# Cross-attention and a mixture of experts: batch 2's gate, rank and scatters beside the first tiles, attention maxima one batch ahead, fewer dummy transposes

## The diff under test

PLAN is ordered anew. T:b, and with it the maxima R of a batch, come earlier against the S steps of the batch before; K:2, KE:2, SE:2 and all of D:2 stand in the tiles' part, and the last scatters of batch 1 (D:1,6 and D:1,7) come ahead of SE:2. O:3,0 and O:3,1 come ahead of step L:-1. Six low parts are on GpSimd (LP:0, 1, 2, 3, 5, 7), two on VectorE, where there were three and five. FILL holds 14 dummy transposes at four steps, where it had 106; the 24 of WARM at the start stay. The buffer ysb of the scattered results has its own memory, not that of xb[:, 2]. Every TensorE step that follows L:-1 takes PSUM bank 2, where before those were batch 3's last steps.

```diff
--- before.py
+++ after.py
@@ -36,7 +36,7 @@
 BEFORE = 5
 STAGED = 4
 WARM = 24
-FILL = {("X", 0): 14, ("P", 0): 6, ("Q", 0): 8, ("R", 0): 1, ("T", 0): 6, ("T", 1): 6, ("T", 2): 6, ("A", 2): 12, ("Y", 2): 20, ("K", 1): 12}
+FILL = {("R", 0, 3, 2): 6, ("T", 0): 2, ("R", 1, 1, 0): 4, ("O", 2, 0): 2}
 
 PHASE_AT = (0, 8, 16, TILES)
 PHASE_BATCHES = (2, 3, 4)
@@ -47,55 +47,55 @@
 YR = 4
 
 PLAN = """
-M:0 R1:0 N:0 KP:0 KP:1 KP:2 KP:3 X:0 KB:0 KB:1 P:0 M:1
-KB:2 KB:3 VP:0 R1:1 Q:0,0 Q:0,1 Q:0,2 R:0,0,0 N:1 R:0,0,1 R:0,0,2 R:0,0,3
-R:0,1,0 R:0,1,1 R:0,1,2 KL:1 R:0,1,3 R:0,2,0 R:0,2,1 R:0,2,2 Q:0,3 KL:2 X:1 P:1
-R:0,2,3 R:0,3,0 R:0,3,1 R:0,3,2 R:0,3,3 Q:1,0 T:0 M:2 KL:3 Q:1,1 R:1,0,0 R:1,0,1
-R:1,0,2 XB:0 R:1,0,3 VC:0 Q:1,2 Q:1,3 XB:1
-S:0,0 R:1,1,0 R:1,1,1 R:1,1,2
-S:0,1 R1:2 N:2 X:2
-S:0,2
-S:0,3 R:1,1,3 R:1,2,0 E:0 V:0,0 R:1,2,1 R:1,2,2 R:1,2,3
-S:0,4 R:1,3,0 XB:2 R:1,3,1 P:2 V:0,1 R:1,3,2 R:1,3,3
-S:0,5 O:0,0
-S:0,6
-S:0,7 T:1 E:1 Q:2,0 V:0,2 LD:0 V:0,3 Q:2,1 Q:2,2 LP:1 M:3 R:2,0,0 R1:3 E:2
-S:1,0 E:3
-S:1,1 R:2,0,1 R:2,0,2 LP:2 R:2,0,3 R:2,1,0 O:0,1 R:2,1,1
-S:1,2 R:2,1,2 V:1,0 A:0 N:3 R:2,1,3 Q:2,3 R:2,2,0 R:2,2,1 W:0
-S:1,3 XB:3 M2:0 R:2,2,2 R2:0 N2:0 X:3 LP:3 V:1,1 P:3
-S:1,4 R:2,2,3 R:2,3,0
-S:1,5 Y:0 R:2,3,1 R:2,3,2 G:0 O:1,0 E:5 Q:3,0 Q:3,1 LD:5
-S:1,6 R:2,3,3 Q:3,2 T:2 R:3,0,0 G2:0
-S:1,7 R:3,0,1 R:3,0,2 K:0 R:3,0,3 SE:0 KE:0 V:1,2 R:3,1,0 G3:0 R:3,1,1
-S:2,0 R:3,1,2 R:3,1,3 D:0,0 D:0,1 V:1,3 D:0,2 D:0,3 D:0,4
-S:2,1 R:3,2,0 O:1,1
-S:2,2 R:3,2,1 A:1 R:3,2,2 Q:3,3 R:3,2,3 W:1 R:3,3,0 M2:1 R:3,3,1 R:3,3,2
-S:2,3 R2:1
-S:2,4 V:2,0 R:3,3,3 D:0,5 N2:1 D:0,6 D:0,7
-S:2,5 SE:1 V:2,1 Y:1 T:3 O:2,0
-S:2,6 V:2,2 G:1 G2:1
-S:2,7 G3:1 K:1 V:2,3 E:4
-S:3,0 KE:1 D:1,0 D:1,1 D:1,2 D:1,3 TB:0 O:2,1 D:1,4 D:1,5 TE:0 D:1,6 A:2
-S:3,1 W:2 LD:4 M2:2
-S:3,2
-S:3,3
-S:3,4 R2:2 V:3,0
-S:3,5 N2:2 E:6 E:7 LD:6 Y:2 V:3,1 LD:7 G:2
+M:0 R1:0 N:0 X:0 M:1 KP:0 KP:1 P:0 KP:2 R1:1 KP:3 KB:0 Q:0,0 Q:0,1 KB:1 N:1 KB:2 R:0,0,0 R:0,0,1 VP:0 KB:3 XB:0
+R:0,0,2 R:0,0,3 Q:0,2 R:0,1,0 R:0,1,1 R:0,1,2 Q:0,3 R:0,1,3 R:0,2,0 KL:1 R:0,2,1 R:0,2,2 X:1 R:0,2,3 R:0,3,0 R:0,3,1
+P:1 R:0,3,2 VC:0 R:0,3,3 Q:1,0 Q:1,1 Q:1,2 T:0 M:2 Q:1,3 R:1,0,0 KL:2 KL:3 R:1,0,1 R:1,0,2 R:1,0,3 R:1,1,0 E:0 E:1
+E:2 R:1,1,1 R:1,1,2 R:1,1,3
+S:0,0 R:1,2,0 R:1,2,1 R1:2 R:1,2,2 N:2
+S:0,1 R:1,2,3 X:2 R:1,3,0
+S:0,2 XB:1 R:1,3,1
+S:0,3 R:1,3,2 XB:2 V:0,0
+S:0,4 P:2
+S:0,5 V:0,1
+S:0,6 R:1,3,3 LP:1 Q:2,0 O:0,0
+S:0,7 Q:2,1 V:0,2 T:1 M:3 E:3 R:2,0,0 LP:0 R:2,0,1 V:0,3 R1:3 R:2,0,2 Q:2,2 Q:2,3 N:3 XB:3 O:0,1 R:2,0,3 R:2,1,0
+S:1,0 R:2,1,1 A:0 LP:2 R:2,1,2
+S:1,1 R:2,1,3
+S:1,2 R:2,2,0 W:0 X:3 R:2,2,1
+S:1,3 M2:0
+S:1,4 R:2,2,2 R:2,2,3 R:2,3,0 R2:0 V:1,0 V:1,1 N2:0 R:2,3,1
+S:1,5 R:2,3,2 Y:0 P:3 SE:0
+S:1,6 G:0 LP:3
+S:1,7 Q:3,0 R:2,3,3 O:1,0 V:1,2 V:1,3 T:2 G2:0 K:0 Q:3,1 Q:3,2 E:5 KE:0 G3:0 O:1,1 D:0,0 R:3,0,0 D:0,1 R:3,0,1 A:1
+R:3,0,2
+S:2,0 R:3,0,3 D:0,2 R:3,1,0 W:1
+S:2,1 R:3,1,1 R:3,1,2 R:3,1,3
+S:2,2 LP:5 Q:3,3 M2:1 V:2,0 R:3,2,0 R:3,2,1 R:3,2,2 R2:1 D:0,3 D:0,4
+S:2,3 R:3,2,3 D:0,5 R:3,3,0
+S:2,4 N2:1 R:3,3,1 D:0,6 R:3,3,2
+S:2,5 R:3,3,3 D:0,7 V:2,1 Y:1
+S:2,6 SE:1 T:3 G:1 G2:1 O:2,0 G3:1
+S:2,7 V:2,2 K:1 E:4
+S:3,0 V:2,3
+S:3,1 KE:1 O:2,1 D:1,0 D:1,1 D:1,2
+S:3,2 TB:0 V:3,0 TE:0 A:2
+S:3,3 D:1,3
+S:3,4 W:2 D:1,4
+S:3,5 M2:2 V:3,1
 S:3,6
-S:3,7 SE:2 G2:2 V:3,2 K:2 KE:2
-L:-1 G3:2 D:1,7 D:2,0 D:2,1 D:2,2 V:3,3 O:3,0
-L:0 D:2,3 O:3,1
-L:1 A:3 D:2,4 D:2,5
-L:2 W:3 M2:3 D:2,6
-L:3 R2:3 D:2,7 TB:1
-L:4 N2:3
-L:5 TE:1 Y:3
-L:6 G:3
-L:7 G2:3 SE:3 GX:3
-L:8 K:3 KE:3 G3:3 D:3,0 D:3,1 D:3,2 D:3,3 D:3,4 D:3,5
-L:9 D:3,6 D:3,7 TB:2
-L:10 TE:2
+S:3,7 LD:4 D:1,5 R2:2 E:6 N2:2 D:1,6 LD:6 V:3,2 V:3,3 Y:2 E:7 O:3,0 O:3,1 G:2 D:1,7 G2:2
+L:-1 K:2 SE:2 KE:2 LP:7 G3:2
+L:0 A:3 TB:1
+L:1 W:3 D:2,0 M2:3 D:2,1 D:2,2 D:2,3 D:2,4 D:2,5 R2:3
+L:2 N2:3
+L:3 D:2,6 TE:1 Y:3
+L:4 G:3 SE:3 D:2,7 G2:3
+L:5 GX:3
+L:6
+L:7
+L:8 K:3 KE:3 G3:3 D:3,0 D:3,1 D:3,2
+L:9 D:3,3 D:3,4 TB:2
+L:10 D:3,5 TE:2 D:3,6 D:3,7
 L:11
 L:12
 L:13
@@ -229,7 +229,7 @@
         warm = sb("warm", [P, 1])
 
         xt = xb[:, 0].rearrange("p t d -> p (t d)")[:, 0:2 * ROWW].rearrange("p (n w) -> p n w", n=2)
-        ysb = xb[:, 2, 0:YR]
+        ysb = sb("ysb", [P, YR, D])
         ehi, elo = qs[1][:, 0, 0:2 * P].rearrange("p (n m) -> p n m", n=2), qs[1][:, 1, 0:2 * P].rearrange("p (n m) -> p n m", n=2)
         meta = sb("meta", [P, TILES, 2])
         sg, hid, hT = qt, osb, xnT
@@ -279,7 +279,7 @@
 
         steps = [(kind,) + tuple(int(n) for n in at.split(",")) for kind, at in (word.split(":") for word in PLAN.split())]
 
-        tail = {("O", last, 1), ("A", last), ("W", last), ("Y", last), ("G", last), ("K", last)}
+        tail = set(steps[steps.index(("L", -1)):])
 
 
 
@@ -607,7 +607,7 @@
                 b = s[1]
                 if kind in reader:
                     w = claim(pe, s)
-                    fill(FILL.get(s[:2], 0) if kind != "Q" or s[2] == 0 else 0, w)
+                    fill(FILL.get(s, 0), w)
                 if kind == "L":
                     step(b, b)
                 elif kind == "KP":
```

## The program it belongs to

```python
x2 = x + attention(layernorm(x), ctx_768)      # 4 x 512 x 128; 16 heads of 8, 77 keys
logits = layernorm(x2) @ gate_w.T              # 8 experts
top_v, top_i = top_k(logits, 2); probs = softmax(top_v)
out = x2 + sum over the 2 chosen experts e of
      prob_e * ((silu(xn @ wg[e].T) * (xn @ wu[e].T)) @ wd[e].T)   # inner width 512
```

## Baseline

| | before |
|---|---|
| median of 3 runs | 258.77 us (257.41 to 259.2) |
| the profiled execution | 260.51 us, span 258.7 us |
| TensorE busy (share of the span) | 220.8 us (85%) |
| VectorE, ScalarE, GpSimd busy | 155.8, 128.0, 120.1 us |
| mean granted TensorE clock | 0.946 |
| chain that ended last, TensorE's share | 60% |

### Its profile

One profiled execution on the slowest core, in us unless ns is written; L12 is line 12 of the kernel. 1 busy time (PEld: TensorE's weight loads), 2 busy tenths in 40 slices (PEclk: granted clock), 3 DMA queues, 4 the chain that ended last, 5 costly groups with the idle time before them and its releaser, 6 DMA issues.

```text
span 258.7 us, 5468 instructions
## 1 busy us (share of the span) xinstructions
PE 220.8 (85%) x1375; PEld 167.4 (65%) x1376; DVE 155.8 (60%) x579; ACT 128.0 (49%) x224; POOL 120.1 (46%) x150
## 2 busy tenths in 40 slices
PE   7997789986898899776999998999999999999400
PEld 6774444552764466433798987889878888898300
DVE  4985937558776857582479777445544455455135
ACT  1552387967356556853445444445445454554000
POOL 7849750695005635752636277743232333333400
PEclk9999999999689999996899999999999999999855
DMA  5910084330200010101221124321111111111068
GB/s 154 369 51 5 5 253 150 120 136 1 82 11 21 31 44 31 44 12 39 66 45 51 43 67 110 104 62 51 37 43 40 34 44 47 41 32 32 9 232 255
DMA packets 19835, 19.41 MB, mean 75 GB/s; under 512 B 2866, under 2 KB 16503, under 8 KB 19814
## 3 DMA queue, kind: packets, MB, share of 16 engines
q1 hardware_dynamic: 16704, 14.66, 19.1%
q0 software_dynamic: 2272, 4.24, 4.9%
q10 hardware_dynamic: 838, 0.25, 0.4%
HBM read 12.60 MB, written 6.73 MB: 75 GB/s over the span
## 4 chain that ended last, share of the span: by engine, by line
PE 60%; DVE 11%; DMA 9%; issue 6%; POOL 6%; ACT 4%; SPq 3%; POOLq 0%; DVEq 0%; ACTq 0%
PE work L597 12%; PE st L575 7%; PE st L576 6%; PE st L577 6%; PE opv L585 6%; PE opv L673 4%; DMA xb<-xg 4%; POOL xg L481 3%; PE st L663 3%; PE work L547 2%; PE work L648 2%; ACT ex L819 2%; PE work L580 2%; DMA split<-nmT 2%; DVE xs L867 2%
## 5 line engine op out<-in xcount | busy, mean ns | idle before, releaser
L491 POOL DMA_INDIRECT yr<-xb,ridx x39 | 38.1, 976 | 62.8 <-DVE xb L891 61.0
L481 POOL DMA_INDIRECT xg<-xs,row x32 | 32.0, 1001 | 36.0 <-DVE xs L1033 22.3
L741 ACT ACTIVATE qt<-st 128x512 f32<-128x512 f32 x39 | 23.4, 599 | 42.2 <-PE st L577 41.1
L597 PE MATMUL work<-wd_s,xnT 128*128 x312 | 41.4, 276 | 1.0 <-DVE xb L891 1.0
L597 PEld LDWEIGHTS work<-wd_s,xnT 128*128 128x128 f32 x312 | 37.9, 192 | 1.4 <-issue 1.4
L819 ACT ACTIVATE ex<-st 77x1024 f32<-77x1024 f32 x32 | 31.6, 1019 | 11.4 <-PE st L663 9.8
L879 DVE TENSOR_TENSOR qs_odd<-work,qs_odd 128x128 fp32r<-128x128 f32 x39 | 11.3, 291 | 42.2 <-ACT qs_odd L745 42.0
L966 DVE TENSOR_REDUCE nmx<-work 128x4 f32<-128x308 f32 x64 | 27.4, 473 | 13.6 <-PE work L648 13.4
L575 PE MATMUL st<-split,qs_odd 128*128 x78 | 34.7, 445 | 0.4 <-DVE qs_odd L879 0.3
L576 PE MATMUL st<-split,qs_odd 128*128 x78 | 31.3, 401 | 0.0
L577 PE MATMUL st<-split,qs_odd 128*128 x78 | 31.2, 400 | 0.0
(11 more groups left out here) (168 smaller groups left out, 372.2 us busy)
## 6 DMA issues: line engine op xcount, KB each, us to landing
wgu_s<-wgu_dram SPq DMA_DIRECT2D x8, 512.0 KB, 5.2
xb<-xg SPq DMA_DIRECT2D x39, 65.0 KB, 1.8
wd_s<-wd_dram SPq DMA_DIRECT2D x8, 256.0 KB, 4.4
xs<-yr SPq DMA_DIRECT2D x4, 512.0 KB, 5.1
xb<-x_dram SPq DMA_DIRECT2D x4, 256.0 KB, 5.5
yr<-xb,ridx POOLq DMA_INDIRECT x39, 2.2
xg<-padrow SPq DMA_DIRECT2D x8, 65.0 KB
xg<-xs,row POOLq DMA_INDIRECT x32, 2.4
```

What stands on the lines that cost most here:

```text
L481: pool.indirect_dma_start(out=xg, out_offset=bass.IndirectOffsetOnAxis(ap=row[:, t, k:k + 1], axis=0), in_=xs[:, t, k, :], in_offset=None) ...
L491: pool.indirect_dma_start(out=yr, out_offset=bass.IndirectOffsetOnAxis(ap=ridx[:, slot:slot + 1], axis=0), in_=ysb[:, slot, :], in_offset= ...
L597: last = nc.tensor.matmul(work[1][:, 0:D], hT[:, c % 2, P * n:P * n + P], wd_s[:, bass.ds(down_e, 1), D * n:D * n + D].rearrange("p a n -> ...
```

## Measured

The kernel now needs 5.4% less time.

| | before | after |
|---|---|---|
| median | 258.79 us (257.41 to 259.2) | 244.69 us (243.12 to 246.13) |
| ratio | | 0.946, 95% interval 0.942 to 0.951 |
| profiled execution, its span | 260.51 us, 258.7 us | 243.47 us, 241.5 us |
| TensorE busy | 220.8 us | 206.5 us |
| mean granted clock | 0.946 | 0.948 |

The kernel became 14.1 us faster, nearly three times the forecast gain. The four executions of the kernel after are two of 243.1 and 243.5 us at a granted clock of 0.948 and two of 245.9 and 246.1 us at 0.927 and 0.914, so a difference of 1 or 2 us from its median is not clear of noise.

The account below looks back on a forecast made before the run. Up to tile 0 it took latency as much as TensorE as the bound, then TensorE. Its sum was 258.8 - 2.8 (scatter) - 3 (dummies and gaps) + 1 (given back) = 254.0 us, with 248 to 260.5 us in 8 of 10 cases.

Parts of the forecast that it names:

- latency as much as TensorE: Up to tile 0: many short steps of four engines in one fixed order; from about 122 us TensorE bounds every tile.
- "1 to 3 us" for dummies and real work in the gaps: Dummies that go, and real work the new order puts into such gaps: 1 to 3 us gained, entered as 3.
- Dummies are in waits, so they cost nothing: The 92 dummies that go cost at most 14.5 us, but mostly fill waits, as the 20 ahead of batch 2's transposes.
- The clock as the way to the other side: In the attention: without dummies the clock falls, costing up to 5 us; about 263 us; slower by over 1% 0.18.
- The scatter ahead of the copy, "2.5 to 3 us": Ahead of tile 0: batch 1's last scatter is issued about 1.3 us after batch 2's rstd, not 4; gains 2.5 to 3 us.
- What was given back, "1 us": Longer way to the first exponential, more low parts on GpSimd, batch 2's rank in the tiles: together 1 us lost.
- a longer way to the first exponential: Ahead of the first exponential: about five more maxima of batch 1; part of the 1 us given back.
- a last low part that holds tile 0: On GpSimd: the last low part follows the row copy and holds tile 0; part of the 1 us given back.
- batch 2's rank in the tiles: Under 1 us of TensorE moved into the tiles; part of the 1 us given back.

## Review

### Why the prediction had the direction right and the size wrong

The kernel became 14.1 us faster where 4.8 were forecast. The main cause is the new order of the steps as a whole. With the old 106 dummies put into the new order the kernel took 249.8 us, so the order gives 9.0 us; the 92 fewer dummies, and the new places of the 14 that are left, give the other 5.1 us, and only in that order. In the old order, taking all 106 away gave nothing (259.8 against 259.0 us). The new buffer and the other PSUM bank are counted with the order here and were not tested alone; they act from the tiles on, and the tiles took 120.6 in place of 121.25 us.

**What bounds the attention.** The prediction said latency as much as TensorE. That holds for the kernel before; it did not draw the consequence. Between batch 1's first score product and batch 2's, 28.8 us before, TensorE was idle for 4.8 us and spent 6.9 us at half clock. After, the same stretch takes 18.95 us, with 0.67 us idle at a full clock. Its 9.85 us are 4.15 us less idle time and 5.7 us less busy time: at most 3.5 us because nothing runs at half clock, some 0.8 us of dummies, and the rest work that stands elsewhere. This stretch alone is over half of the result, also when it is taken at the 27.25 us that the same steps needed in another execution. The prediction saw only the dip of the clock in it and priced neither the dip nor the idle time.

**The step that failed: "1 to 3 us" for dummies and real work in the gaps.** The prediction gave this for the 92 dummies that go and for the real work that the new order puts into waits, and entered 3 us. It was read from one place, where 20 dummies fill a wait that goes on after them. The two stretches from batch 1's first score product to batch 3's fell from 48.4 to 33.75 us. With the same dummies in both orders they fell to 34.8 us, 13.5 us less; 2.8 us of that were given back ahead of the first score product. The 14.1 us, less 1.6 us of the scatter and with the 1.8 us given back added, leave some 14 us for the term: it was short by some 11 us.

**Dummies are in waits, so they cost nothing.** The prediction assumed this for most of them. It is true for the order before and false for the order after. Put back into the new order, they cost 5.1 us. By the traces 2.6 us of these lie between batch 3's first score product and tile 0, where 20 dummies held batch 2's transposes for 1.8 us after their rows were ready. The same dummies can be free, paid back or dear: in the old order with one copy and one scatter moved, the kernel took 251.2 us with them and 258.5 us without, since the clock between batch 3's first score product and tile 0 then fell from 1.00 to 0.64. The Trainium skill, in TensorE: Matmul & The Clock Gate, Part 1, says that the clock is set by how busy the array has lately been. The trace of the kernel before agrees, with 0.55 from 66.0 to 73.4 us, after 1.43 us of work in 3.7 us.

**The clock as the way to the other side.** The prediction's risk was that without dummies the clock falls in more of the attention and the kernel gets slower. The risk was real in the old order: without dummies the mean clock was 0.901 in place of 0.946, and the busy time saved was lost again. It was misjudged for the new one. Between the first score product and batch 3's the clock of the new order is 1.00 with only 2 dummies in that time, and TensorE is idle for only 1.5 us there. Ahead of the first score product it is 0.90 in place of 1.00, but the old dummies put back only raised it to 0.95 and made that stretch 1.0 us longer. In the old order the dip in the middle of the attention followed a stall of VectorE. With the stall removed the clock stayed full in one trace and was at half for some 3.5 us in another, in the same steps; so the stall is not shown to be the only reason, and those 3.5 us did not make the stretch longer.

**A cost that the prediction did not see.** VectorE's norm of batch 0 and a low part of GpSimd ran at once; four operations took 3.16 us in place of 1.12. With GpSimd's copy moved ahead of that low part, the old kernel took 256.2 in place of 259.0 us. The Trainium skill, in SBUF — State Buffer, Who interferes with whom, says that VectorE, in the modes in which it uses two ports, and GpSimd exclude each other: whoever issues first has the shared pair for the whole instruction. The trace agrees, as GpSimd's low part starts first and ends at 61.31 + 2.37 = 63.68 us, and VectorE's remaining three operations start at 63.69. The 2.67 us copy that the prediction rested on was a collision too: it takes 0.61 us alone and ran beside VectorE's low parts, which took from 110.23 to 112.59 us.

**The scatter ahead of the copy, "2.5 to 3 us".** The mechanism was right and its size was not. The last scatter starts 1.6 us after the end of GpSimd's rstd operation for batch 2 in place of 4.1 us, where 1.3 us were forecast; but the rstd, the scatter and the load took 0.9 us longer together, so that tile 0's transpose comes 9.1 us after the rstd's start in place of 10.6. In the old order this move alone gave 6.0 us; its trace shows 3.9 us on the way to tile 0, and 2.15 us in the tiles, whose first ones no longer ran at half clock. In the new order the tiles begin at half clock as before, and the last scatter behind the copy again makes the way to tile 0 1.6 us longer by one pair of traces (246.4 against 244.7 us, within the noise); the copy meets less of VectorE's work there and takes 1.37 us.

**What was given back, "1 us".** The prediction expected a longer way to the first exponential, a last low part that holds tile 0, and batch 2's rank in the tiles. The first score product came 1.8 us later; four more maxima of batch 1 stand ahead of it, not five. The low part behind the copy did not hold tile 0; it ended at 101.8 us, 1.6 us before the tile's transpose. Batch 2's rank beside the tiles (the last step of its gate and its scatters stood there before too) cost nothing to be seen: the tiles took 120.6 in place of 121.25 us.

**What stays open.** The order's 9.0 us can't be split between the maxima, the new places of values and gates, and the low parts that went from VectorE to GpSimd: with norms, queries and maxima alone in the new order the kernel took 262.4 us, slower than either whole order. The two single moves gave 2.8 and 6.0 us in the old order; together the median showed 7.6 us with a wide interval, while their stages add up. That this is nearly 9.0 us does not make them the cause: over half of their gain lies from batch 3's first score product on, where the new order with the old dummies won 0.7 us.

### What to carry to other kernels

Before a new order is priced, cut the span at marks that both orders have (here each batch's first score product) and ask of each stretch how long TensorE was idle and how much of its work ran at half clock: apart from work moved between stretches, that is the most a better order can win in it. Time at half clock is an upper bound, since other waits can absorb what a full clock gives back. Dummies have no price of their own. They are free in a wait, worth their time where the clock would fall, and pure cost once the order is dense or they stand in the chain that ends last, so they are counted again after each reordering. Look for operations that take several times their usual time beside another engine's; one moved step can take such a collision away.

### What the hardware showed that was not expected

- Four 128x128 norm operations of VectorE took 3.16 us beside a 128x1024 subtraction of GpSimd that had started 0.07 us earlier, and 1.12 us without it. In the new order the same neighbours took 3.15 us. A 128x512 copy of GpSimd took 2.67, 2.50 and 1.37 us beside VectorE's low parts and 0.61 us alone.
- Removing 106 dummy transposes raised TensorE's busy time in one stretch, from 18.05 to 19.52 us, since the clock fell from 0.92 to 0.65.
- The same steps got different clocks: from 62 to 66 us TensorE did 3.2 us of work in two traces, with the copy moved alone and with both moves; from 66 to 70 us its granted clock was 1.00 in the first and 0.60 and then 0.55 in the second. The stretch from S:1,0 to S:2,0 took 25.49 and 25.34 us.
